# Two transformer layers with local attention: v held stationary in two column tiles, the inverse row sums spread by TensorE, and the norms of q and k from Ln, Exp and a Newton step

### Which function is being tuned?

```python
def _layer(x, wqkv, qs, ksc, wo, lg, lb, w1, b1, w2, b2):
    h = shift_token(x)
    q, k, v = jnp.split(h @ wqkv, 3, axis=-1)
    q, k, v = (to_heads(q), to_heads(k), to_heads(v))
    q = l2norm(q) * qs
    k = l2norm(k) * ksc
    q, k = rotary_xpos(q, k)
    o = local_attention(q, k, v)          # softmax over the own window and the one before
    x = x + o.transpose(0, 2, 1, 3).reshape(b, n, INNER) @ wo
    h = layernorm(shift_token(x)) * lg + lb
    a, g = jnp.split(h @ w1 + b1, 2, axis=-1)
    return x + (a * gelu(g)) @ w2 + b2
```

### What was edited?

- times_v: v is now stationary (128 x 64 for one head) and the transposed probabilities move (128 columns). The two heads of a pair go to two column tiles of the array (tile positions 0 and 64), in turn, and write the two partition halves of M. The output arrives in M already transposed, and not yet divided by the row sums. The number of matmuls stays 8 for a half with two windows and 4 with one.
- Division: VectorE inverts the row sums (no longer after times_v), GpSimd spreads each inverse over 64 columns (rwide), ScalarE copies M to SBUF (oU), TensorE transposes rwide into M, VectorE multiplies M by oU. The copy of the transposed output by ScalarE is gone, as is the product on VectorE ahead of the transposes.
- Norms: GpSimd's power becomes Ln and Exp on ScalarE (ahead of the second four heads' Exps) and four small products and sums on GpSimd.
- ScalarE's evacuation of the bank X[2] is split in two: the transposed x first, then the new copy of M, then the transposed normalised rows. The table of Ln and Exp is loaded by name in even steps.

```diff
+    rwide = sq[:, 1].rearrange("p h d -> p (h d)")
...
+        def spread_inverses(t):
+            pool.wait_ge(s_ri, t + 1)
+            need(pool, s_R, t)
+            nc.gpsimd.tensor_tensor(sq[:, 1], rinv[:].unsqueeze(2).to_broadcast([P, LHEADS, LDIM]),
+                                    one_col[:].unsqueeze(2).to_broadcast([P, LHEADS, LDIM]), ALU.mult).then_inc(s_rw, 1)
+
         def norms(t, p):
-            pool.wait_ge(s_ss, 2 * t + 2)
+            pool.wait_ge(s_gs, t + 1)
+            nc.gpsimd.tensor_tensor(newton[:], guess[:], guess[:], ALU.mult).then_inc(s_nw, 1)
+            pool.wait_ge(s_nw, 3 * t + 1)
+            nc.gpsimd.tensor_tensor(newton[:], newton[:], ssc[:], ALU.mult).then_inc(s_nw, 1)
+            pool.wait_ge(s_nw, 3 * t + 2)
+            nc.gpsimd.tensor_tensor(newton[:], newton[:], three_halves[:], ALU.add).then_inc(s_nw, 1)
+            pool.wait_ge(s_nw, 3 * t + 3)
             need(pool, s_pr, 2 * t - 2)
-            nc.gpsimd.tensor_tensor(rn[p][:], ssc[:], half[:], ALU.pow).then_inc(s_rn, 1)
+            nc.gpsimd.tensor_tensor(rn[p][:], newton[:], guess[:], ALU.mult).then_inc(s_rn, 1)
...
         def one(n, par, r, layer):
             for w_ in range(TILES):
                 T = TILES * n + w_
+                if tile_exists(T - 1):
+                    spread_inverses(T - 1)
                 if tile_exists(T - 2):
                     slot = (w_ - 2) % TILES
                     cols = slice(slot * P, (slot + 1) * P)
-                    pool.wait_ge(s_hTe, T + 2)
+                    pool.wait_ge(s_hne, T - 1)
                     nc.gpsimd.tensor_tensor(hnT[:, LOW, :, cols], hnT32[:], hnT[:, HIGH, :, cols], ALU.subtract
                                             ).then_inc(s_hnl, 1)
...
-        def evacuate_hT(T, n, w_, layer):
+        def evacuate_hT(T, w_):
 
             act.wait_ge(s_hT, T + 2)
             if tile_exists(T + 1):
@@ -1047,7 +1072,13 @@
                 nc.scalar.activation(hT1[p][:, HIGH, 1:P + 1], X[2][:, P:2 * P], ACT.Copy)
 
                 last_col = zero_col[:] if (w_ + 1) % TILES == TILES - 1 else X[2][:, 2 * P - 1:2 * P]
-                last = nc.scalar.activation(hT1[1 - p][:, HIGH, 0:1], last_col, ACT.Copy)
+                nc.scalar.activation(hT1[1 - p][:, HIGH, 0:1], last_col, ACT.Copy).then_inc(s_hTe, 1)
+
+        def evacuate_hnT(T, n, w_, layer):
+
+            act.wait_ge(s_hT, T + 2)
+            if tile_exists(T + 1):
+                act.wait_ge(s_hTl, T + 2)
             if tile_exists(T - 2):
                 n2, w2_ = back(n, w_, 2)
                 W2 = W[layer(0 if w_ >= 2 else -1)]
@@ -1056,7 +1087,7 @@
                     for dst in (hnT[:, HIGH, ct, w2_ * P:(w2_ + 1) * P], hnT32[:, ct]):
                         last = nc.scalar.activation(dst, X[2][:, (2 + ct) * P:(3 + ct) * P], ACT.Identity,
                                                     bias=W2["ln_b"][:, ct:ct + 1], scale=W2["ln_g"][:, ct:ct + 1])
-            last.then_inc(s_hTe, 1)
+                last.then_inc(s_hne, 1)
...
+        def guess_norms(t):
+            act.wait_ge(s_ss, 2 * t + 2)
+            nc.scalar.activation(ln_ss[:], ssc[:], ACT.Ln, scale=-2.0).then_inc(s_ls, 1)
+            act.wait_ge(s_ls, t + 1)
+            need(act, s_rn, t)
+            nc.scalar.activation(guess[:], ln_ss[:], ACT.Exp, scale=-0.5).then_inc(s_gs, 1)
...
-                    evacuate_hT(T, n, w_, layer)
+                    evacuate_hT(T, w_)
                 if tile_exists(T - 1):
-                    act.wait_ge(s_oT, T)
-                    nc.scalar.activation(oT[:], M[:], ACT.Copy).then_inc(s_oTe, 1)
+                    act.wait_ge(s_AV, T)
+                    nc.scalar.activation(oU[:], M[:].rearrange("p (b q) -> p b q", q=P), ACT.Copy).then_inc(s_oU, 1)
+                if tile_exists(T - 2):
+                    evacuate_hnT(T, n, w_, layer)
                 if live:
                     exps(T, w_, 0)
...
                 if feed:
                     gate(T, 1, w_, layer)
+                if w_ % 2 == 0:
+                    nc.scalar.preload_act_table_set("natural_log_exp_and_others")
+                if tile_exists(T + 1):
+                    guess_norms(T + 1)
                 if live:
                     exps(T, w_, 1)
...
-            nc.vector.tensor_scalar(ssc[:], ss[:], 1e-24, None, ALU.max).then_inc(s_ss, 1)
+            nc.vector.tensor_scalar(ssc[:], ss[:], 1e-24, -0.5, ALU.max, ALU.mult).then_inc(s_ss, 1)
...
+                if tile_exists(T - 1):
+                    dve.wait_ge(s_pr, 2 * T)
+                    need(dve, s_rw, T - 1)
+                    nc.vector.reciprocal(rinv[:], rs[1 - p][:]).then_inc(s_ri, 1)
                 if live:
                     low_qkT(T, 0, p)
                 if live:
                     low_qkT(T, 1, p)
                 if feed:
                     value(T, 0, w_, layer)
-                if tile_exists(T - 1):
-                    dve.wait_ge(s_AV, T)
-                    nc.vector.reciprocal(rinv[:], rs[1 - p][:]).then_inc(s_ri, 1)
-                    dve.wait_ge(s_ri, T)
-                    nc.vector.tensor_tensor(o_n[:].rearrange("p (h d) -> p h d", d=LDIM),
-                                            M[:].rearrange("p (h d) -> p h d", d=LDIM),
-                                            rinv[:].unsqueeze(2).to_broadcast([P, LHEADS, LDIM]), ALU.mult
-                                            ).then_inc(s_on, 1)
                 if tile_exists(T + 1):
                     low_hT(T, w_)
+                if tile_exists(T - 1):
+                    dve.wait_ge(s_R, T)
+                    nc.vector.tensor_tensor(oT[:], M[:].rearrange("p (b q) -> p b q", q=P), oU[:], ALU.mult
+                                            ).then_inc(s_oTn, 1)
...
-            if not (isinstance(T, int) and T < 0):
-                pe.wait_ge(s_hTe, T + 1)
+            if tile_exists(T - 1):
+                need(pe, s_hTe, T + 1 if not isinstance(T, int) else min(T + 1, ALL_TILES))
+            need(pe, s_hne, T - 2)
...
-            for e in range(2):
-                for ps in range(2):
-                    i, h = 2 * e + ps, 4 * hf + 2 * ps + e
-                    for a in range(slots):
-                        first = hf == 0 and i == 0 and a == 0
-                        last = nc.tensor.matmul(M[:, h * LDIM:(h + 1) * LDIM], PT[hf][:, i, a * P:(a + 1) * P],
-                                                v[:, w_ if a == w_ % 2 else w_ - 1, h * LDIM:(h + 1) * LDIM], start=first,
-                                                stop=(hf == 1 and i == 3 and a == slots - 1), skip_group_check=True)
+            for ps in range(2):
+                b = 2 * hf + ps
+                for a in range(slots):
+                    for e in range(2):
+                        rows, h = slice(64 * e, 64 * e + 64), 2 * b + e
+                        last = nc.tensor.matmul(M[rows, b * P:(b + 1) * P],
+                                                v[:, w_ if a == w_ % 2 else w_ - 1, h * LDIM:(h + 1) * LDIM],
+                                                PT[hf][:, 2 * e + ps, a * P:(a + 1) * P],
+                                                start=(b == 0 and a == 0), stop=(b == IH - 1 and a == slots - 1),
+                                                tile_position=(0, 64 * e), skip_group_check=True)
             if hf == 1:
                 last.then_inc(s_AV, 1)
...
-                    pe.wait_ge(s_on, T)
+                    pe.wait_ge(s_rw, T)
+                    pe.wait_ge(s_oU, T)
                     for b in range(IH):
-                        last = nc.tensor.transpose(M[:, b * P:(b + 1) * P], o_n[:, b * P:(b + 1) * P], ident[:])
-                    last.then_inc(s_oT, 1)
+                        last = nc.tensor.transpose(M[:, b * P:(b + 1) * P], rwide[:, b * P:(b + 1) * P], ident[:])
+                    last.then_inc(s_R, 1)
                 if tile_exists(T + 1):
                     projection_ready(T + 1, layer(0 if w_ < 3 else 1))
                     project(0, s_q)
                 if tile_exists(T - 1):
-                    pe.wait_ge(s_oTe, T)
+                    pe.wait_ge(s_oTn, T)
                     wo = W[layer(0 if w_ >= 1 else -1)]["o"]
                     for b in range(IH):
                         last = nc.tensor.matmul(M[:, 0:CH], oT[:, b], wo[:, b], start=(b == 0), stop=(b == IH - 1))

```

More of the change, by code:

```diff
@@ L57, in head_attention @@
     ident, identr, half = consts["ident"], consts["identr"], consts["minus_half"]
-    ones_row, minus_identb = consts["ones_row"], consts["minus_identb"]
+    minus_identb = consts["minus_identb"]
     def sb(name, shape, dtype=F32):
@@ L639, in make_constants @@
          "identb": sb("identb", [P, P], BF16), "minus_identb": sb("minus_identb", [P, P], BF16),
-         "minus_half": sb("half", [P, 16]), "ones_row": sb("ones", [1, P])}
+         "minus_half": sb("half", [P, 16])}
     s_i = ctx.enter_context(nc.semaphore("c_identity"))
@@ L645, in _ @@
```

(46 more changed lines are left out.)

### What did one profiled run look like?

The page is one execution under the profiler, slowest core; times in us unless marked ns, Lnnn a source line. Parts: engine busy times, 40 slices in busy tenths (PEclk is TensorE's granted clock), DMA queues, the critical chain, the costliest instruction groups (busy, mean ns, idle before and its releaser), DMA issues.

```text
span 4531.3 us, 100718 instructions
## 1 busy us (share of the span) xinstructions
PE 4281.6 (94%) x36928; PEld 3555.6 (78%) x36928; DVE 2996.9 (66%) x5876; ACT 2887.6 (64%) x7008; POOL 2303.6 (51%) x1655
## 2 busy tenths in 40 slices
PE   5999999999999689999999999999999999999998
PEld 3767676676776478888888888888888888888887
DVE  3878787787888555565655555555666666666664
ACT  3656665666666367666766666666666666666664
POOL 3888888898889533333333333323333333333331
PEclk8999999999999899999999999999999999999998
DMA  6443454344533100000000000000000000000000
GB/s 105 69 62 60 65 73 66 60 64 64 72 58 50 44 27 13 13 16 18 16 14 16 20 14 16 18 25 16 20 21 25 18 23 18 28 18 23 18 23 24
DMA packets 175121, 160.11 MB, mean 35 GB/s; under 512 B 22175, under 2 KB 173558, under 8 KB 174582
## 3 DMA queue, kind: packets, MB, share of 16 engines
q1 hardware_dynamic: 174582, 153.04, 18.5%
HBM read 52.31 MB, written 25.17 MB: 17 GB/s over the span
## 4 chain that ended last, share of the span: by engine, by line
PE 46%; DVE 7%; issue 6%; ACT 4%; POOL 2%; SPq 0%; DMA 0%; DVEq 0%; ACTq 0%; POOLq 0%
PE b_X L1404 10%; PE b_M L1449 7%; PE b_F L1475 7%; PE b_M L1527 5%; PE b_F L1554 5%; PE b_S L1429 4%; PE b_S L1438 3%; PE b_M L1518 2%; PE b_S L1420 2%; ACT b_p L1167 1%; ACT b_hn L1066 1%; POOL b_rn L989 1%; PE b_X L1504 1%; DVE b_ss L1193 1%; PE b_X L1500 1%
## 5 line engine op out<-in xcount | busy, mean ns | idle before, releaser
L255 POOL TENSOR_TENSOR a_z<-a_p 128x1024 f32<-128x1024 f32 x256 | 603.8, 2359 | 216.1 <-ACT a_p L342 214.2
L1167 ACT ACTIVATE b_p<-b_S,b_nb,b_rn 128x256 f32<-128x256 f32 (+1 forms) x1024 | 537.4, 534 | 232.4 <-DVE b_nb L1217 231.6
L342 ACT ACTIVATE a_p<-a_S 128x512 f32<-128x512 f32 x1024 | 528.3, 602 | 218.6 <-PE a_S L532 215.5
L1404 PE MATMUL b_X<-b_wqkv,b_hT 128*128 128x512 f32 x2304 | 649.0, 417 | 3.9 <-DVE b_hT L1241 1.3
L1475 PE MATMUL b_F<-b_hnT,b_w 128*114 128x256 f32 (+1 forms) x4608 | 626.6, 285 | 5.7 <-issue 5.7
L1475 PEld LDWEIGHTS b_F<-b_hnT,b_w 128*114 128x114 f32 (+1 forms) x4608 | 571.5, 177 | 18.6 <-issue 5.9
L982 POOL TENSOR_TENSOR b_t<-b_t 128x512 f32<-128x512 f32 x128 | 165.7, 1294 | 790.2 <-DVE b_t L1191 790.2
L1404 PEld LDWEIGHTS b_X<-b_wqkv,b_hT 128*128 128x128 f32 x2304 | 418.2, 190 | 91.9 <-issue 9.1
L1226 DVE TENSOR_SCALAR b_a<-b_F,w_b 114x256 f32<-114x256 f32 (+1 forms) x384 | 183.7, 478 | 425.9 <-ACT b_g L1086 424.6
L426 DVE TENSOR_TENSOR a_p<-a_p,a_O 128x1536 f32<-128x1536 f32 x256 | 447.1, 1747 | 4.2 <-ACT a_O L319 3.8
L1449 PE MATMUL b_M<-b_v,b_PT 128*128 128x64 f32 x3584 | 444.7, 276 | 0.0
(11 more groups left out here) (146 smaller groups left out, 9170.4 us busy)
## 6 DMA issues: line engine op xcount, KB each, us to landing
a_q<-a_parts SPq DMA_DIRECT2D x256, 128.0 KB, 5.0
a_k<-a_parts SPq DMA_DIRECT2D x256, 128.0 KB, 5.1
a_x<-in_x SPq DMA_DIRECT2D x16, 512.0 KB, 4.2
a_xr<-in_x SPq DMA_DIRECT2D x64, 128.0 KB, 4.7
x_after_heads<-a_n SPq DMA_DIRECT2D x64, 128.0 KB, 5.1
b_x<-x_after_heads SPq DMA_DIRECT2D x16, 512.0 KB, 3.9
x_after_layer<-b_xo SPq DMA_DIRECT2D x32, 256.0 KB, 2.2
b_x<-x_after_layer SPq DMA_DIRECT2D x16, 512.0 KB, 3.9
```

Of the source, the lines that this page charges most:

```text
L255: nc.gpsimd.tensor_tensor(z8[:], e[:, 0:8], e[:, 8:16], ALU.add).then_inc(s_zt, 1)
L342: nc.scalar.activation(probs[u % NE][:, hs], S[:, hs], ACT.Exp, scale=HDIM ** -0.5).then_inc(s_exp, 1)
L1167: last = nc.scalar.activation(probs[hf][:, i, keys(w_)], SB[:, i, keys(w_)], ACT.Exp, bias=nb[hf][:, i:i + 1], scale=rn[w_ % 2][:, h:h + 1 ...
L1404: last = nc.tensor.matmul(X[i][:], hT_of(k, a), wqkv[:, b, k, i * INNER:(i + 1) * INNER], start=(k == 0 and (a, b) == PART_PAIRS[0]), stop ...
```

### What were the times without the change?

| | before |
|---|---|
| time, median of 3 runs | 4529.18 us (4528.78 to 4534.6) |
| the profiled execution's own time | 4533.12 us |
| its span | 4531.3 us |
| TensorE (PE) busy | 4281.6 us, 94% |
| weight loads (PEld) busy | 3555.6 us, 78% |
| VectorE (DVE) busy | 2996.9 us, 66% |
| ScalarE (ACT) busy | 2887.6 us, 64% |
| GpSimd (POOL) busy | 2303.6 us, 51% |
| chain that ended last | PE 46%, DVE 7%, issue 6%, ACT 4%, POOL 2% |

### What did the forecast say?

TensorE was taken to set the pace in the layers, busy 2352 of 2400 us. 1.35 us per tile gained less 0.4 given back, taken as 0.9 x 128 = 115 us, gave 4415 us, range 4365 to 4490.

### Did it help?

Faster: a run takes 2.5% less time than it did.

| | before | changed |
|---|---|---|
| time, median | 4528.98 us (4527.07 to 4534.6) | 4415.64 us (4412.26 to 4419.11) |
| the profiled execution's own time | 4533.12 us | 4419.11 us |
| its span | 4531.3 us | 4417.3 us |

The ratio is 0.9748, with a 95% interval of 0.9731 to 0.9765: 113 us less.

What follows compares the result with a forecast made beforehand.

Steps and rivals of the forecast that it cites:

- The term of times_v: TensorE's times_v matmuls: 16 records in 1.0 us instead of 1.8; 1.35 us per tile, 170 us over 128 tiles.
- Off the path: Outside TensorE: GpSimd sheds 2.92 us of power, gets four small operations and a 1.3 us spread; ScalarE gains about 0.6 us.
- Given back: TensorE, arriving 1 us earlier, waits some 0.5 us at k's transposes in even steps; with the scores, 0.4 us per tile off.
- a little: At the scores: a small further TensorE wait, given no size of its own, within the 0.4 us per tile taken off.
- a fair exchange: TensorE's transposes: the spread of the inverses costs the four transposes that the old output cost.
- The way to a slower time: In times_v: column tiles do not overlap, each half about 0.4 us dearer, some 4620 us; chance of slower 0.11.

### Why was the prediction right in its sum, and wrong in two of its steps?

**The main cause.** The kernel became 113 us faster because two matmuls of times_v in different column tiles of TensorE run at once. With the same matmuls put into a single column tile, and everything else as in the changed kernel, it took 4555.0 us, 26 us slower than before the change and 139 us slower than the changed kernel (4415.6 us). With both tiles used, but one after the other instead of in turn, it took 4487.5 us. Sixteen records took 1.89 us in one tile, 1.51 us one tile after the other and 1.02 us in turn, and 1.73 to 1.81 us before the change. So what else the change holds (the swap of operands, the new order of the division, the norms) makes no gain without the overlap.

**The term of times_v held.** The prediction read from the chain of waits that twelve score records, spread over two halves of the array, take 0.92 us where twelve of equal width in one tile take 1.42 us, and carried that to times_v: 16 records in 1.0 us instead of 1.8 us. Measured were 1.02 to 1.03 us against 1.73 to 1.81 us, so 0.70 us came in the second four heads and 0.79 us in the first. For tiles with one window it had 0.35 us less per half, and 0.25 to 0.32 us less came. The sum was 1.35 us per tile forecast and 1.25 us measured, 160 us in all against 170 us. The Trainium skill, in "TensorEngine Tiling (Array Packing)", Performance Considerations, recommends this swap with two column tiles where 64 columns stream, and its Overview puts the speedup at up to 2x. The runs here agree: 1.89 us to 1.02 us for two tiles instead of one, a factor of 1.85.

**Off the path, as forecast.** GpSimd's power of -0.5 took 2.92 us per tile and even stood in the chain of waits, at 5.8% of a stretch. The prediction put it off the path. With the power put back and Ln, Exp and Newton step taken out, the changed kernel took 4413.0 us, the same time. A chain that runs through an engine and ends in 4.03 us of "issue", a time in which it waits for nothing that the profile shows, was no evidence of a limit.

**Given back: a wait in the wrong place, and costs left out.** The prediction took off 0.4 us per tile: in even steps TensorE would wait some 0.5 us to transpose k, which VectorE scales late there, and a little at the scores. At the transposes of k no wait came. They started 0.7 us after VectorE had scaled k, and from the start of q's transposes to that of k's TensorE took 0.44 us before and after. In all 0.62 us per tile were given back, in five places:

- 0.26 us, 33 us in all, ahead of the w2 matmuls, where ScalarE's chain of even steps ends on TensorE earlier. Transposed probabilities, table load (1.28 us), Gelu and gate release VectorE's product with the Gelu, and the w2 matmuls wait for that. This wait rose from 7.0 to 30.4 us in 2300 us. With Copy in place of Gelu, and so without table loads, the changed kernel took 4382.6 us, 33 us less, with that wait down to 12.3 us. What was left lies in the first tile of each sequence of the second half of the stretch; in the one looked at, VectorE came to the product 3.2 us after ScalarE was done, busy with its own work until then. The kernel before took 4507.2 us without table loads, 22 us less, so 11 us of the 33 are what the change adds to their cost.
- 0.10 us ahead of times_v, where the array changes to column tiles.
- 0.06 us at the first scores, which in the second tile of a sequence wait for VectorE's last subtraction on k. That is the prediction's "a little". With one column tile, where times_v is long again, this step was no longer than before (0.49 us against 0.51 us), so it is a wait and not a cost of the tiles.
- 0.05 us at the transposes of q, once in eight tiles, where TensorE stood 11.0 us in 2300 us instead of 5.3 us for nothing that the profile shows.
- 0.15 us around the projections of k and v and the transposed probabilities of the first four heads, in part TensorE's waits for the Exps. The kernel with one column tile had it too, so it does not come with the overlap.

The last four were left out or called "a little", and no run takes one of them away alone.

**Not foreseen: a wait that vanished.** The prediction counted the four transposes as a fair exchange. But the old ones waited for a chain: times_v, then the inverse, then VectorE's product, and only then the transposes. The new ones need just ScalarE's copy and an operand that GpSimd made earlier. With that wait gone, the step from the first scores to the transposes fell from 0.99 to 0.89 us. The same product also stood ahead of VectorE's subtractions on hT, which the projection of q needs. The change put it behind them, and the step from the transposes to that projection fell from 0.53 to 0.41 us. Together these are 0.22 us per tile, 28 us, read from the trace and not shown by a run of their own. So 1.25 - 0.62 + 0.22 = 0.85 us per tile against 1.35 - 0.4 = 0.95, which the prediction rounded down to 0.9. The agreement within 1 us of 4415 is luck in part: the 0.62 us given back less the 0.22 us not foreseen happen to be the 0.40 us that were taken off for another wait.

**The way to a slower time** was named rightly and over-priced. Without overlap it forecast some 4620 us; the run with one column tile took 4555.0 us. A half of 16 was 0.1 us dearer than before, not 0.4 us. The prediction had added an exposed load to each record. But the records followed each other by 0.12 us, hardly more than the 0.11 us of the transposed probabilities (8 records in 0.88 us), which move 128 columns too, so no such load shows.

**Where the array changes its tiles.** The two transposes ahead of times_v took 0.21 to 0.28 us to the next start before, and 0.31 to 0.38 us in every kernel whose times_v has stationary operands of 64 columns, with or without overlap in them. The Trainium skill says in "TensorEngine Tiling (Array Packing)", under Key Properties, that a change of tiling mode drains the engine. The traces agree ahead of times_v, with about 0.1 us. Behind it nothing shows: the mask matmuls that follow took 0.52 to 0.54 us to the next start, before and after, in tiles with two windows where the scores behind them did not wait. None of the runs takes this cost away alone, so its share of the time is read from the trace and not shown by an experiment.

### What carries over to other kernels?

Where a matmul moves only 64 columns past a stationary operand of 128, swap the operands and put two of them in different column tiles in turn; look in the profile at the spacing of records and not at the length of one, which does not show the overlap. The swapped matmuls without a second tile took 1.89 us here instead of 1.73 to 1.81 us, so count on the swap only if both tiles are used, and best if the order can alternate (1.02 us; 1.51 us one tile after the other). When TensorE is 98% busy, price the gain from its own work, and then look for the engine chain with the least slack to the end, following its first consumer on TensorE and not its last.

### What was not expected of the hardware?

A single change between column tiles hides more than one record. With eight records, four in one tile and then four in the other took 0.59 to 0.60 us, as in turn (0.59 us) and against 1.02 us in one tile. With sixteen, eight and then eight took 1.51 us against 1.02 us in turn and 1.89 us in one tile. One change hid 0.38 to 0.43 us, which is three to four records of 0.12 us. Why it is that many stays open.
